# A bf16 copy of x in DRAM for the second residual pass, and a split first W3 block in the expert loop

## What was changed

There are two parts. First, at the start of the program, ahead of the first Wg load, GpSimd's queue copies x into a new DRAM tensor `xbf` as bf16, in two transfers. After the output projection, `bufB` is filled from `xbf` in four transfers of 4 tiles each, where it was filled from x in two, and each tile waits for its own transfer. Second, in the first W3 block of each expert, TensorE waits for the second last gated product before seven of the eight k steps of a half, and for the last one before the eighth.

```diff
--- before.py
+++ after.py
@@ -41,6 +41,7 @@
     w2_d = nc.dram_tensor("w2", [NEXP, DM, FF], F32, kind="ExternalInput").ap()
     w3_d = nc.dram_tensor("w3", [NEXP, FF, DM], F32, kind="ExternalInput").ap()
     yout = nc.dram_tensor("y", [L, DM], F32, kind="ExternalOutput").ap()
+    xbf_d = nc.dram_tensor("xbf", [L, DM], BF16, kind="Internal").ap()
 
     ident_dram = nc.inline_tensor(np.eye(128, dtype=ml_dtypes.bfloat16), name="identc")
     identf8_dram = nc.inline_tensor(np.eye(8, dtype=np.float32), name="identf8c")
@@ -277,6 +278,12 @@
 
         wait("tensor", ve, ve.n)
         wait("tensor", ac, ac.n)
+        xq0.n += 16
+        on("gpsimd", lambda e, _h=xq0.h: e.dma_start(
+            out=xbf_d[0:4 * 128, :], in_=xin[0:4 * 128, :]).then_inc(_h, 16))
+        xq1.n += 16
+        on("gpsimd", lambda e, _h=xq1.h: e.dma_start(
+            out=xbf_d[4 * 128:16 * 128, :], in_=xin[4 * 128:16 * 128, :]).then_inc(_h, 16))
         with nc.psum_tensor("pg0", [128, 1024], F32) as pg0, \
              nc.psum_tensor("pg1", [128, 1024], F32) as pg1, \
              nc.psum_tensor("slW", [128, 2048], BF16) as slW, \
@@ -594,14 +601,16 @@
             slT_rel = [None, None]
             abuf = [gvw[:, 2048:4096], gvw[:, 4096:6144]]
             wait("gpsimd", te, TE_B3)
-            xq0.n += 16
-            on("gpsimd", lambda e, _h=xq0.h: e.dma_start(
-                out=bufB[:, 0:4 * 2048].rearrange("p (t d) -> p t d", t=4),
-                in_=xin[0:4 * 128, :].rearrange("(t p) d -> p t d", p=128)).then_inc(_h, 16))
-            xq1.n += 16
-            on("gpsimd", lambda e, _h=xq1.h: e.dma_start(
-                out=bufB[:, 4 * 2048:16 * 2048].rearrange("p (t d) -> p t d", t=12),
-                in_=xin[4 * 128:16 * 128, :].rearrange("(t p) d -> p t d", p=128)).then_inc(_h, 16))
+            wait("gpsimd", xq0, 16)
+            wait("gpsimd", xq1, 16)
+            xch = [S(f"xch{k}") for k in range(4)]
+            for k in range(4):
+                xch[k].n += 16
+                on("gpsimd", lambda e, _k=k, _h=xch[k].h: e.dma_start(
+                    out=bufB[:, _k * 4 * 2048:(_k + 1) * 4 * 2048].rearrange(
+                        "p (t d) -> p t d", t=4),
+                    in_=xbf_d[_k * 4 * 128:(_k + 1) * 4 * 128, :].rearrange(
+                        "(t p) d -> p t d", p=128)).then_inc(_h, 16))
             for t in range(TL):
                 sl = t % 2
                 wait("tensor", ve, VE_ATTN)
@@ -631,7 +640,7 @@
                 spl = spill.load(lambda e, _i=i, _t=t: e.dma_start(
                     out=yout[_t * 128:(_t + 1) * 128, :], in_=abuf[_i],
                     accum_op=ALU.add))
-                wait("vector", xq0 if t < 4 else xq1, 16)
+                wait("vector", xch[t // 4], 16)
                 v_cp = emit("vector", lambda e, _i=i, _t=t: e.scalar_tensor_tensor(
                     out=bufB[:, _t * 2048:(_t + 1) * 2048], in0=abuf[_i], scalar=1.0,
                     in1=bufB[:, _t * 2048:(_t + 1) * 2048],
@@ -775,6 +784,7 @@
             pva_rel = None
             pw_rel = [None, None]
             last_gv = None
+            gv_ev7 = {}
 
             c1q = {(0, 0): col_load(wc1, w1_d, 0, 0, c1sl[0], 16)}
             c2q = {(0, 0): col_load(wc2, w2_d, 0, 0, c2sl[0], 16)}
@@ -861,6 +871,7 @@
                             op=ALU.mult), inc=ve)
                         last_gv = emit("vector", lambda e, _g=gv_sl: e.tensor_tensor(
                             out=_g, in0=_g, in1=vs_scr, op=ALU.mult), inc=ve)
+                        gv_ev7[fm] = last_gv
                     wc1.release(s1, [(te, v_g)])
                     wc2.release(s2, [(te, v_v)])
 
@@ -873,25 +884,57 @@
                         c3q[(e_ + 1, 0)] = col_load(wc3, w3_d, e_ + 1, 0, c3sl[(mD + 1) % 2], KW3)
                     s3 = c3q[(e_, mD)]
                     use("tensor", s3)
-                    wait("tensor", ve, last_gv)
+                    if mD > 0:
+                        wait("tensor", ve, last_gv)
                     v_w3 = None
                     for h in range(2):
                         sl = h
                         if pw_rel[sl] is not None:
                             wait("tensor", ve, pw_rel[sl])
 
-                        def w3g(e, _mD=mD, _h=h, _i=s3[0], _sl=sl):
-                            ins = None
-                            for k in range(KW3):
+                        if mD == 0:
+                            wait("tensor", ve, gv_ev7[6])
+
+                            def w3a(e, _h=h, _i=s3[0], _sl=sl):
+                                ins = None
+                                for k in range(KW3 - 1):
+                                    lhsT = c3sl[_i][:, k * 128:(k + 1) * 128]
+                                    for n2 in range(2):
+                                        nn = _h * 1024 + n2 * 512
+                                        ins = e.matmul(out=pws[_sl][:, n2 * 512:(n2 + 1) * 512],
+                                                       lhsT=lhsT,
+                                                       rhs=gvw[:, k * 2048 + nn:k * 2048 + nn + 512],
+                                                       start=(k == 0), stop=False)
+                                return ins
+                            emit("tensor", w3a, inc=te)
+                            wait("tensor", ve, last_gv)
+
+                            def w3b(e, _h=h, _i=s3[0], _sl=sl):
+                                ins = None
+                                k = KW3 - 1
                                 lhsT = c3sl[_i][:, k * 128:(k + 1) * 128]
                                 for n2 in range(2):
                                     nn = _h * 1024 + n2 * 512
                                     ins = e.matmul(out=pws[_sl][:, n2 * 512:(n2 + 1) * 512],
                                                    lhsT=lhsT,
                                                    rhs=gvw[:, k * 2048 + nn:k * 2048 + nn + 512],
-                                                   start=(k == 0), stop=(k == KW3 - 1))
-                            return ins
-                        v_w3 = emit("tensor", w3g, inc=te)
+                                                   start=False, stop=True)
+                                return ins
+                            v_w3 = emit("tensor", w3b, inc=te)
+                            continue_body = True
+                        else:
+                            def w3g(e, _mD=mD, _h=h, _i=s3[0], _sl=sl):
+                                ins = None
+                                for k in range(KW3):
+                                    lhsT = c3sl[_i][:, k * 128:(k + 1) * 128]
+                                    for n2 in range(2):
+                                        nn = _h * 1024 + n2 * 512
+                                        ins = e.matmul(out=pws[_sl][:, n2 * 512:(n2 + 1) * 512],
+                                                       lhsT=lhsT,
+                                                       rhs=gvw[:, k * 2048 + nn:k * 2048 + nn + 512],
+                                                       start=(k == 0), stop=(k == KW3 - 1))
+                                return ins
+                            v_w3 = emit("tensor", w3g, inc=te)
                         wait("vector", te, v_w3)
                         dst = bufB[:, mD * 2048 + h * 1024:mD * 2048 + h * 1024 + 1024]
                         if e_ == 0:
```

## The program it belongs to

```python
def _hgrn_forward(x, Wi, Wf, Wg, g_norm_weight, Wo):
    i = jnp.einsum('bld,ed->ble', x, Wi)
    f = jnp.einsum('bld,ed->ble', x, Wf)
    gate = jax.nn.sigmoid(f)
    i_in = jax.nn.silu(i) * (1.0 - gate)
    ...
    _, o = jax.lax.associative_scan(combine, (gate, i_in), axis=1)
    g = jnp.einsum('bld,ed->ble', x, Wg)
    rms = jax.lax.rsqrt(jnp.mean(jnp.square(g), axis=-1, keepdims=True) + EPS)
    out = g * rms * g_norm_weight * (o * jax.nn.sigmoid(o))
    return jnp.einsum('ble,de->bld', out, Wo)

logits = xf @ router_w.T
topk_vals, topk_idx = jax.lax.top_k(logits, TOP_K)
topk_weights = jax.nn.softmax(topk_vals, axis=-1)
gate = jax.nn.silu(jnp.einsum('nd,edf->enf', xf, w1))
value = jnp.einsum('nd,edf->enf', xf, w2)
expert_out = jnp.einsum('enf,efd->end', gate * value, w3)

x = L0_attn_hidden_states
x = x + _L0_attn_ref(_layernorm(x, axis=-1), ...)
x = x + _L0_ffn_ref(_layernorm(x, axis=-1), ...)
```

## Baseline

| | |
|---|---|
| time, median of 2 runs | 4264.67 us (4241.12 to 4288.21) |
| profiled execution, its time | 4245.75 us |
| profiled execution, span of its slowest core | 4243.4 us |
| TensorE matmul busy | 3761.0 us, 89% of the span |
| VectorE busy | 1317.4 us, 31% |
| DMA moved by GpSimd's queue | 176.22 MB, 35.3% of the 16 engines' span |
| DMA moved by SyncE's queue | 33.61 MB, 3.5% |
| shares of the chain that ended last | TensorE 81%, DMA 8%, VectorE 8%, ScalarE 2% |

### Profiler output for the unedited kernel

The page is one execution under the profiler, slowest core; times in us unless marked ns, Lnnn a source line. Parts: engine busy times, 40 slices in busy tenths (PEclk is TensorE's granted clock), DMA queues, the critical chain, the costliest instruction groups (busy, mean ns, idle before and its releaser), DMA issues.

```text
span 4243.4 us, 43583 instructions; the slowest of 8 cores (4216.9 to 4243.4 us)
## 1 busy us (share of the span) xinstructions
PE 3761.0 (89%) x18832; PEld 1774.1 (42%) x18832; DVE 1317.4 (31%) x1154; ACT 366.3 (9%) x347; POOL 323.1 (8%) x360
## 2 busy tenths in 40 slices
PE   0698999989923699999999999999999999999992
PEld 0354444434412344444444444444444444444442
DVE  5222355542226322322322322322222232232231
ACT  3122121110012000000000000000000000000000
POOL 0000000000000000100100100000010010010011
PEclk9899999999965899999999999999999999999995
DMA  8721312102186343433433344244343343344239
GB/s 218 129 36 26 60 30 40 31 5 37 28 131 106 31 40 35 43 36 35 45 37 36 35 43 42 28 40 40 33 43 35 35 45 36 32 43 40 23 35 158
DMA packets 416236, 212.61 MB, mean 50 GB/s; under 512 B 399392, under 2 KB 399392, under 8 KB 409648
## 3 DMA queue, kind: packets, MB, share of 16 engines
q0 software_dynamic: 413296, 176.22, 35.3%
q1 hardware_dynamic: 2752, 33.61, 3.5%
HBM read 318.89 MB, written 50.33 MB: 87 GB/s over the span
## 4 chain that ended last, share of the span: by engine, by line
PE 81%; DMA 8%; DVE 8%; ACT 2%; issue 1%; DVEq 0%; POOL 0%; SPq 0%; ACTq 0%; POOLq 0%
PE pw L889 21%; PE pga L828 21%; PE pva L843 21%; PE po L573 5%; PE pg L332 5%; DMA y<-gvw 5%; PE pi L473 3%; PE pf L473 3%; DVE fsc L505 2%; DMA fsc<-x 1%; DMA wsc<-wg 1%; DVE bufB L513 1%; DVE fsc L512 1%; ACT fsc L509 1%; DVE bufA L257 1%
## 5 line engine op out<-in xcount | busy, mean ns | idle before, releaser
L889 PE MATMUL pw<-gvw,wsc 128*128 128x512 bf16 x4096 | 899.0, 383 | 18.7 <-DVE gvw L862 18.7
L828 PE MATMUL pga<-bufA,wsc 128*128 128x512 bf16 x4096 | 907.2, 380 | 0.0
L843 PE MATMUL pva<-bufA,wsc 128*128 128x512 bf16 x4096 | 904.9, 379 | 0.0
L889 PEld LDWEIGHTS pw<-gvw,wsc 128*128 128x128 bf16 x4096 | 403.4, 99 | 514.3 <-issue 41.5
L828 PEld LDWEIGHTS pga<-bufA,wsc 128*128 128x128 bf16 x4096 | 400.6, 98 | 486.8 <-issue 6.8
L843 PEld LDWEIGHTS pva<-bufA,wsc 128*128 128x128 bf16 x4096 | 400.8, 98 | 483.3
L763 POOL DMA_DIRECT2D wsc<-w x256 | 258.1, 1010 | 2486.0 <-PE pga L828 1172.7
L901 DVE TENSOR_TENSOR bufB<-pw,bufB 128x1024 bf16<-128x1024 f32 x224 | 274.3, 1225 | 523.1 <-PE pw L889 523.1
L855 DVE TENSOR_TENSOR gvw<-fsc,pga 128x1024 bf16<-128x1024 f32 x128 | 156.3, 1221 | 780.3 <-ACT fsc L851 780.3
L851 ACT ACTIVATE fsc<-pga 128x1024 f32<-128x1024 f32 x128 | 131.1, 1024 | 2475.7 <-PE pga L828 2475.7
L859 DVE TENSOR_TENSOR scr<-pva,fsc 128x1024 bf16<-128x1024 f32 x128 | 156.8, 1225 | 577.3 <-PE pva L843 577.3
(11 more groups left out here) (111 smaller groups left out, 1328.6 us busy)
## 6 DMA issues: line engine op xcount, KB each, us to landing
wsc<-w POOLq DMA_DIRECT2D x128, 512.0 KB, 6.4
y<-gvw POOLq DMA_DIRECT2D x32, 1024.0 KB, 14.1
wsc<-w POOLq DMA_DIRECT2D x128, 256.0 KB, 4.5
fsc<-x SPq DMA_DIRECT2D x16, 1024.0 KB, 5.6
wsc<-wg POOLq DMA_DIRECT2D x16, 512.0 KB, 5.2
wsc<-wo POOLq DMA_DIRECT2D x16, 512.0 KB, 5.1
gvw<-wi POOLq DMA_DIRECT2D x16, 512.0 KB, 5.2
gvw<-wf POOLq DMA_DIRECT2D x16, 512.0 KB, 6.9
```

The costliest lines, as they stand in the source:

```text
L828: ins = e.matmul(out=pga[:, n2 * 512:(n2 + 1) * 512], lhsT=lhsT, rhs=bufA[:, k * 2048 + nn:k * 2048 + nn + 512], start=(k == 0), stop=(k = ...
L843: ins = e.matmul(out=pva[:, n2 * 512:(n2 + 1) * 512], lhsT=lhsT, rhs=bufA[:, k * 2048 + nn:k * 2048 + nn + 512], start=(k == 0), stop=(k = ...
L889: ins = e.matmul(out=pws[_sl][:, n2 * 512:(n2 + 1) * 512], lhsT=lhsT, rhs=gvw[:, k * 2048 + nn:k * 2048 + nn + 512], start=(k == 0), stop= ...
```

## Forecast, written ahead of the run

The prediction took DMA to bound the kernel at the start and in the residual pass. Its terms +70 - 30 - 18 gave +22 us on 4246 us, about 4268 us, range 4225 to 4320 us.

## On the chip

Slower: a run takes 0.55% more time than it did.

The changed kernel takes 1.0055 times as long as the kernel before, 95% interval 1.004 to 1.0069: about 23 us on 4245 us (times of 4265.78 to 4273.68 us against 4241.12 to 4248.71 us). The profile of the changed kernel is of a second execution, read on core 5, the core of the page before (span 4266.1 us against 4243.4 us, granted clock 0.956 against 0.952).

The account below looks back on a forecast made before the run.

Parts of the forecast that it names:

- +70 us on the chain: Start of the kernel: the cast copy adds 75 to 90 us of DMA time, little finding a gap, delaying the Wg matmuls.
- the copy of x to y crowding out a Wg load: Start: a 48.9 us Wg load lands at 181 us, when the 110.2 us copy of x to y ends.
- starved x tiles: Start, worst case: cast copy at the 110 us copy's pace or worse, no residual gain, 4340 us; over 2% slower had chance 0.10.
- -30 us: Residual pass: the bf16 read has half the source bytes, so waits of 16.9 and 49.6 us shrink together by about 30 us.
- The 74 us: Residual pass before: time to cast x into SBUF, taken as 16.9 + 57.4 us for the two transfers.
- the later adds into y: Residual pass, after the first add into y: these adds were to keep their pace.
- The 75 us at the low end: Start: low end of the 75 to 90 us of DMA time forecast for the cast copy in DRAM.
- -18 us: Expert loop: of 18.7 us idle, 2.3 us for each expert, nearly all goes, covered by fourteen matmuls taking 3 us.

## Afterwards

### Why the prediction was right

**The main cause of the outcome: a cast copy of x in DRAM was added where the DMA engines were already nearly full.** The prediction took 75 to 90 us of DMA for the copy, of which little would find a gap, and +70 us on the chain. The copy took 91 us and the third Wg load, for which TensorE waits, landed 78 us later in the changed kernel (258.74 against 180.94 us). With the copy alone, read by nobody, the kernel took 72 us more than before (one time, 4324.84 us, against 4253.2 us on the same chip). With the same copy cut into 16 pieces and moved to a stage with a DMA share of 0.20, where the start of the kernel before had 0.82 (first 95 us) and 1.02 (the 65 us behind), it took 4195.63 us (one time), 58 us less than the kernel before.

**It is the sum that counts, not who is held up.** The prediction argued from the copy of x to y crowding out a Wg load and named starved x tiles only as the worst case. Both are seen: x tiles came with waits of 39.52 and 31.00 us until the cast copy was through. But with the cast copy issued behind the x tiles, the tiles were on time (82 us) and the Wg load landed at 264.06 us all the same; the kernel took 4269.89 and 4274.72 us, about 21 us more than before. In that run the Wg load also stood behind the cast copy on its own queue, which alone would hold it; but in the kernel before it landed at the end of the y copy, on the other queue, at 181 us. The Trainium skill, "DMA: Bandwidth & Descriptors", section "Issuing engines are not separate DMA queues", says that transfers started by different engines run on the same 16 DMA engines and interleave; the traces agree, with the cast copy and the y copy at 177 and 178 us side by side, and at 91 and 111 us where they did not meet.

**The residual pass.** The prediction took -30 us: the f32 read of x was put at 16.9 + 57.4 = 74 us, the bf16 read at half of that, 37 us, if the bytes read set the pace and at no less than before if the bytes written do. The 74 us is wrong. The two f32 transfers were issued 0.74 us apart, so the 57.4 us of the second hold the 16.9 us of the first, and the whole read took 58.1 us. The bf16 reads took 36.3 us. That this meets the 37 us is luck: half of 58.1 us is 29 us, so neither bytes read nor bytes written alone set the pace here. The two waits on the chain that were to shrink by about 30 us fell from 16.89 and 49.64 us to 10.43 and 34.54 us, 21.6 us in all, as much as the read became shorter (21.8 us). The pass as a whole is 26 us shorter; the other 4 us come from the later adds into y, which were to keep their pace. The path was right; the size, worked out from the 74 us, was not. The 75 us at the low end for the copy in DRAM rest on the same 74 us.

**The W3 split.** The term was -18 us, the idle time of 2.3 us for each of eight experts. The split alone gained about 34 us (ratio 0.9914, interval 0.9891 to 0.9937), and an expert's period fell by 3.5 us, from 337.97 to 334.45 us. The term counted only the time in which TensorE stood still. Behind each stop of 2.35 us its granted clock was 0.50 for a few microseconds (6 and 9 matmuls in windows of 2 us that hold 11 at full clock), which made the W3 group about 1.8 us longer (an estimate: 112.37 us for 512 matmuls, where 480 at full clock take 103.61 us). The split removes both, 4.2 us, but in two of seven periods on the core read the clock fell once at the change of experts instead, so that 3.5 us are left on average. In the changed kernel the loop gained 27.7 us on core 7 and 23.1 us on core 5; on core 5 TensorE waited 1.8 us for W3 blocks, and the rest of the difference between the two cores stays open.

**The sum.** +70 - 30 - 18 = +22 us was forecast. Measured on core 5 were +78 at the start, -26 in the residual pass, -23 in the loop (-28 on core 7) and -9 in the last adds into y, with +3 in small steps between, and +23 us in the time (1.0055 on 4245 us). The sign and the rough size come from the mechanism, a start that costs more than the two gains together. That the total is within 1 us is luck: the start cost 8 us more and the pass gave 4 us less than forecast, the loop gave 5 to 10 us more, and the change does nothing to the last adds, whose stretch took 94 to 108 us on the cores profiled here; why it is shorter on core 5 stays open.

### What to carry to other kernels

A preparatory copy is priced by the DMA share of the stage that it is put in, not by its own length: the same 16 MB read cost 72 us at a share near 1 and about nothing, spread in pieces, at a share of 0.20. Look for the stage with idle DMA engines before moving work from a late phase to the start, and cut the copy so that loads behind it on its queue don't wait for all of it. When two transfers are issued one behind the other on a queue, check their issue times before adding their times to landing: the second can hold the first. When a short stop of TensorE is removed, price the slow matmuls behind the stop as well as the stop.

### What the runs showed of the hardware

A stop of TensorE of 2.35 us was enough here to bring the granted clock from 1.00 to 0.50 in the matmuls behind it, in each of the eight experts of the kernel before on core 5, and in the expert looked at the clock was back at 1.00 some 5 us after the restart; those slow matmuls cost about 1.8 us on top of the stop. Behind a wait of 1.0 us at the change of experts it fell in two of seven periods of the kernel with the split alone (core 3), and in none of the kernel before (core 5).

Casting x from f32 to bf16 took 91 us into DRAM, beside the loads of the start, and 58 us into SBUF; the plain copy inside DRAM, with twice the bytes written, took 111 us. Into SBUF, the transfer that only moved bf16 landed 230 GB/s where the one that cast f32 landed 145 GB/s.
